# A two-component mixture fit re-laid with (chunk, component, cluster) on the partitions and TensorE forming logits and moments

### What does this kernel compute?

```python
v5 = jnp.einsum('bchw,ck->bkhw', x, soh / jnp.maximum(scnt, 1.0)[None, :])   # x: 8,256,64,64 after a strided conv
wa = v5.reshape(b, K, h * w).transpose(0, 2, 1)
mu, var = _gmm_fit(wa)
...
def _gmm_fit(data):                      # b, P = 4096, k = 8
    mu = data[:, pick, :]                # first and last pixel
    var = jnp.broadcast_to(data.var(axis=1, keepdims=True) + EPS, mu.shape)
    wts = jnp.full((b, N), 1.0 / N)
    for _ in range(EM_ITERS):            # 10
        diff2 = ((data[:, :, None, :] - mu[:, None, :, :]) ** 2 / var[:, None, :, :]).sum(-1)
        logdet = jnp.log(var).sum(-1)
        logp = -0.5 * (diff2 + logdet[:, None, :] + k * log2pi) + jnp.log(wts)[:, None, :]
        resp = jax.nn.softmax(logp, axis=2)
        Nk = resp.sum(1)
        mu = jnp.einsum('bpn,bpk->bnk', resp, data) / Nk[..., None]
        ex2 = jnp.einsum('bpn,bpk->bnk', resp, data ** 2) / Nk[..., None]
        var = jnp.maximum(ex2 - mu ** 2 + EPS, EPS)
        wts = Nk / P
    return (mu, var)
...
y = sigmoid(einsum('bkn,kn->bk', box, w_conv))       # box: mu ordered by var
out = bilinear_up_x2(repeat((1 + y[:, slabel]) * x, 2, axis=1) * w_up) + sx
# then bias, 2x FIR upsampling, leaky ReLU, 2x FIR downsampling of all 512 channels
```

### What does the change do?

The data now lie as (chunk of 512 pixels, component, cluster) on the 128 partitions: 8 x 2 x 8, each cluster mean present once for each component, with 512 pixels along the row. The means go as they are from one bank to `data`. ScalarE squares data minus mu in one pass with a bias for each partition; four matmuls with the squares as weights form the logits with pixels on the partitions, a fifth adds the offsets. After the softmax over two components, four matmuls with a transposed copy of data and its squares (`feat`) as weights form the moments, a mask takes each partition's own set, and a matmul folds the chunks together. Small VectorE operations pick each partition's own value. Behind the rounds the parameters are spread to rows again with one more matmul.

```diff
@@ -60,8 +59,17 @@
     parts["ident"] = np.eye(P, dtype=np.float32)
     parts["fold"] = (p[:, None] % 32 == p[None] % 32).astype(np.float32)
     parts["slot"] = (p[:, None] % 32 == np.arange(K)[None]).astype(np.float32)
-    parts["first_row"] = np.broadcast_to((p[:, None] == 0).astype(np.float32), (P, P))
-    parts["last_row"] = np.broadcast_to((p[:, None] == P - 1).astype(np.float32), (P, P))
+    c, n, k = p // (N * K), p // K % N, p % K
+    sets = np.arange(SETS)
+    own_set = (sets[None] == p[:, None] // K).astype(np.float32)
+    parts["same_k"] = (k[:, None] == k[None]).astype(np.float32)
+    parts["set_half"] = (0.5 * own_set).astype(np.float32)
+    parts["set_eighth"] = (own_set / K).astype(np.float32)
+    parts["set_norm"] = (-0.5 * np.log(2 * np.pi) * own_set).astype(np.float32)
+    parts["own_chunk"] = ((sets[None, None] // N == c[:, None, None]) & (np.arange(2)[None, :, None] == n[:, None, None])).astype(np.float32).reshape(P, -1)
+    parts["own_n"] = (sets[None] % N == n[:, None]).astype(np.float32)
+    parts["ends"] = np.stack([(p // K == 0), (p // K == SETS - 1)], axis=1).astype(np.float32)
+    parts["first_sets"] = (np.arange(N * K)[None] == p[:, None]).astype(np.float32)
...
                 ohn = ohn_pad[:, :, 0:K]
-                sohp = sb("sohp", [P, CB, 32])
+                sohp = sb("sohp", [P, CB, 2, 32])
...
@@ -453,36 +456,23 @@
 
                     def means_of(k):
 
-                        q, h = divmod(k, 2)
                         pe.wait_ge(own_ready, 2 * (k + 1))
-                        for c in (2 * h, 2 * h + 1):
-                            px = q * QPX + c * QUARTER
-                            for cb in range(CB):
-                                mm = pe.matmul(bank[4 + q][32 * c:32 * (c + 1), 0:QUARTER], sohp[:, cb, :], own_px[:, cb, px:px + QUARTER],
-                                               start=(cb == 0), stop=(cb == CB - 1), skip_group_check=True)
-                        if h == 1:
+                        q, half = divmod(k, 2)
+                        for cb in range(CB):
+                            mm = pe.matmul(bank[4][32 * q:32 * (q + 1), :], sohp[:, cb, half, :], own_px[:, cb, k * CHUNK_PX:(k + 1) * CHUNK_PX],
+                                           start=(half == cb == 0), stop=(half == cb == 1), skip_group_check=True)
+                        if k == CHUNKS - 1:
                             mm.then_inc(mean_mm, 1)
-
-                    def turn_means(q):
-
-                        pe.wait_ge(mean_copied, q + 1)
-                        for x in range(QUARTER // P):
...
-                            mm = pe.transpose(bank[4 + q][:, QUARTER + x * P:QUARTER + (x + 1) * P], cm[q][:, x * P:(x + 1) * P], ident)
-                        mm.then_inc(mean_turned, 1)
 
                     pe.wait_ge(soh_ready, 2)
                     for k in range(4):
                         means_of(k)
                     own_groups(60, 63)
-                    turn_means(0)
-                    turn_means(1)
                     means_of(4)
                     means_of(5)
                     conv_chunk(ALL - 1)
-                    turn_means(2)
                     means_of(6)
                     means_of(7)
-                    turn_means(3)
 
...
 
-                    def copy_means(q):
-                        act.wait_ge(mean_mm, q + 1)
...
@@ -537,18 +516,11 @@
                     act.wait_ge(cl_copied, 2)
                     nc.scalar.activation(cl_dev, cl, ACT.Square, bias=cl_neg[:, 0:1],
                                          accum_out=spread[:, 0:1]).then_inc(cl_spread, 1)
-                    own_out(5)
-                    copy_means(0)
-                    copy_means(1)
-                    own_out(6)
-                    copy_data(0)
-                    copy_data(1)
-                    copy_means(2)
-                    own_out(7)
-                    copy_data(2)
-                    copy_means(3)
-                    copy_data(3)
-                    act.wait_ge(data_ready, NQ)
+                    for k in (5, 6, 7):
+                        own_out(k)
+                    act.wait_ge(mean_mm, 1)
+                    nc.scalar.activation(data[:], bank[4][:], ACT.Copy, accum_out=stat[:, 2:3]).then_inc(data_ready, 1)
+                    act.wait_ge(data_ready, 1)
...
                     chain(v.tensor_scalar(cnt1[:], bank[7][:, 0:K], 1.0, None, ALU.max))
                     chain(v.reciprocal(cnt1[:], cnt1[:]))
-                    v.tensor_tensor(sohp[:, :, 0:K], soh[:], cnt1[:, None, :].to_broadcast([P, CB, K]), ALU.mult).then_inc(soh_ready, 1)
+                    for half in range(2):
+                        ins = v.tensor_tensor(sohp[:, :, half, 16 * half:16 * (half + 1)].rearrange("p b (n k) -> p b n k", n=N),
+                                              soh[:, :, None, :].to_broadcast([P, CB, N, K]),
+                                              cnt1[:, None, None, :].to_broadcast([P, CB, N, K]), ALU.mult)
+                    ins.then_inc(soh_ready, 1)
                     v.wait_ge(soh_ready, 2)
                     v.wait_ge(wc_loaded, 16)
...
+                sq = sb("sq", [P, CHUNK_PX])
+                dev = sb("dev", [P, 1])
+                mean = sb("mean", [P, 1])
+                feat = sb("feat", [P, 4, CHUNKS, 2, K])
...
@@ -931,19 +924,38 @@
                         mm = pe.transpose(bank[5][0:K, j * P:(j + 1) * P], soh[:, j, :], ident)
                     mm.then_inc(soh_mm, 1)
 
-                    pe.matmul(bank[0][:, 0:K], const("first_row"), data[:, :, 0], start=True, stop=True)
-                    pe.matmul(bank[0][:, K:NK], const("last_row"), data[:, :, G_PX - 1], start=True, stop=True)
+                    for j in range(4):
+                        mm = pe.transpose(bank[3][:, j * P:(j + 1) * P], data[:, j * P:(j + 1) * P], ident)
+                    mm.then_inc(turned, 1)
                     pe.wait_ge(moments, 1)
-                    pe.matmul(bank[1][:, 0:K], ones[:], sums[:, 0, 0:K], start=True, stop=True).then_inc(moments_mm, 1)
-                    pe.wait_ge(moments, 2)
-                    pe.matmul(bank[2][:, 0:K], ones[:], sums[:, 0, K:2 * K], start=True, stop=True).then_inc(moments_mm, 1)
+                    pe.matmul(bank[4][:, 0:3], const("same_k"), stat[:], start=True, stop=True).then_inc(moments_mm, 1)
+                    pe.wait_ge(devs_summed, 1)
+                    pe.matmul(bank[1][:, 0:1], const("same_k"), dev[:], start=True, stop=True).then_inc(moments_mm, 1)
+                    pe.wait_ge(feat_ready, 2)
                     for r in range(EM_ITERS):
 
-                        pe.wait_ge(summed, 2 * r + 2)
-                        pe.matmul(bank[3][:, 0:N * (2 * K + 1)], ones[:], sums[:].rearrange("p n f -> p (n f)"),
-                                  start=True, stop=True).then_inc(total, 1)
+                        pe.wait_ge(squared, r + 1)
+                        pe.wait_ge(set_w_ready, r + 1)
+                        for j in range(4):
+                            pe.matmul(bank[0][:, j * SETS:(j + 1) * SETS], sq[:, j * P:(j + 1) * P], set_w[:],
+                                      start=(j == 0), stop=False, skip_group_check=True)
+                        pe.wait_ge(set_off_ready, r + 1)
+                        pe.matmul(bank[0][:, 0:4 * SETS], ones[:], set_off[:, None, :].to_broadcast([P, 4, SETS]),
+                                  start=False, stop=True, skip_group_check=True).then_inc(logp_mm, 1)
+                        pe.wait_ge(resp_ready, r + 1)
+                        for j in range(4):
+                            mm = pe.matmul(bank[1][:, 0:SETS], feat[:, j].rearrange("p c s k -> p (c s k)"), resp[:, j, :],
+                                           start=(j == 0), stop=(j == 3))
+                        mm.then_inc(sums_mm, 1)
+                        pe.wait_ge(resp_summed, r + 1)
+                        pe.matmul(bank[3][:, 0:N], ones[:], resp_n[:], start=True, stop=True).then_inc(count_mm, 1)
+                        pe.wait_ge(own_sums_ready, r + 1)
+                        pe.matmul(bank[2][:, 0:2 * SETS], const("same_k"), own_sums[:].rearrange("p s c -> p (s c)"),
+                                  start=True, stop=True).then_inc(fold_mm, 1)
                         if r == 5:
                             lin(0)
+                    pe.wait_ge(rows_set, 1)
+                    pe.matmul(bank[4][:, 0:2 * N * K], ones[:], rows_in[:].rearrange("p v s -> p (v s)"), start=True, stop=True).then_inc(rows_out, 1)
                     pe.wait_ge(yb_ready, 1)
                     pe.matmul(bank[0][:, 0:C], y_b[:], soh_t[:], start=True, stop=True).then_inc(gate_mm, 1)
...
                     nc.scalar.preload_act_table_set("natural_log_exp_and_others")
+                    act.wait_ge(mean_ready, 1)
+                    nc.scalar.activation(sq[:], data[:], ACT.Square, bias=mean[:, 0:1], scale=-1.0, accum_out=dev[:]).then_inc(devs_summed, 1)
```

(214 more changed lines are left out.)

20 lines of the change are left out of this document (1 added, 19 removed).

### What does the profiler show before the change?

The page is one execution under the profiler, slowest core; times in us unless marked ns, Lnnn a source line. Parts: engine busy times, 40 slices in busy tenths (PEclk is TensorE's granted clock), DMA queues, the critical chain, the costliest instruction groups (busy, mean ns, idle before and its releaser), DMA issues.

```text
span 1548.0 us, 32139 instructions; the slowest of 8 cores (1537.9 to 1548.0 us)
## 1 busy us (share of the span) xinstructions
PE 1414.5 (91%) x11547; PEld 1229.6 (79%) x11547; DVE 998.1 (64%) x2091; ACT 834.0 (54%) x1715; POOL 618.3 (40%) x967
## 2 busy tenths in 40 slices
PE   3999992019999999999999999999999999999998
PEld 0445431019999999999999999999999999999998
DVE  1224516877776776777777677777777777776775
ACT  0111011116666666666666666666666666666665
POOL 2640000114444444444444444444444444444451
PEclk9998996559999999999999999999999999999999
DMA  8998975001222222222222222222222222222111
GB/s 272 340 332 298 322 283 136 7 0 42 62 62 62 62 70 69 67 63 62 62 63 62 63 62 62 62 63 62 72 70 75 72 65 62 63 62 62 35 28 42
DMA packets 129308, 150.15 MB, mean 97 GB/s; under 512 B 37504, under 2 KB 103040, under 8 KB 120960
## 3 DMA queue, kind: packets, MB, share of 16 engines
q1 hardware_dynamic: 129152, 148.10, 32.4%
HBM read 110.33 MB, written 37.75 MB: 96 GB/s over the span
## 4 chain that ended last, share of the span: by engine, by line
PE 78%; DVE 3%; issue 2%; ACT 1%; POOL 0%; DVEq 0%; POOLq 0%
PE bank L978 30%; PE twin L956 12%; PE bank L988 12%; PE bank L966 12%; PE twin L966 12%; DVE prod L1148 0%; PE bank L926 0%; PE bank L927 0%; DVE sums L1152 0%; DVE maha L1135 0%; DVE wdiff L1131 0%; DVE diff L1122 0%; ACT sq L1021 0%; PE bank L943 0%; POOL lift L900 0%
## 5 line engine op out<-in xcount | busy, mean ns | idle before, releaser
L978 PE MATMUL bank<-down_t,leaky 128*128 128x128 f32 x4096 | 498.3, 275 | 0.2 <-DVE leaky L1212 0.2
L978 PEld LDWEIGHTS bank<-down_t,leaky 128*128 128x128 f32 x4096 | 478.9, 191 | 0.5 <-issue 0.3
L907 POOL TENSOR_TENSOR x_l<-x_sum,x_h 128x256 fp32r<-128x256 f32 x256 | 187.4, 732 | 656.1 <-ACT x_h L1044 656.1
L1212 DVE SCALAR_TENSOR_TENSOR leaky<-twin,slope_t 128x512 f32<-128x512 f32 x256 | 177.1, 692 | 308.0 <-ACT slope_t L1057 308.0
L1050 ACT ACTIVATE dn_h<-bank 128x512 fp32r<-128x512 f32 x256 | 153.3, 599 | 299.6 <-PE bank L978 299.6
L1219 DVE TENSOR_TENSOR up_l<-twin,up_h 128x512 fp32r<-128x512 f32 x256 | 177.0, 691 | 42.3 <-ACT up_h L1038 12.5
L1038 ACT ACTIVATE up_h<-twin 128x512 fp32r<-128x512 f32 x256 | 153.3, 599 | 57.4 <-PE twin L956 57.2
L1203 DVE SCALAR_TENSOR_TENSOR x_sum<-lift,coef,img 128x128 f32<-128x128 f32 x512 | 180.9, 394 | 0.0
L1212 DVE SCALAR_TENSOR_TENSOR leaky<-bank,slope_t 128x512 f32<-128x512 f32 x256 | 177.1, 692 | 0.6 <-ACT slope_t L1057 0.6
L1225 DVE TENSOR_TENSOR dn_l<-bank,dn_h 128x512 fp32r<-128x512 f32 x256 | 174.2, 681 | 1.6 <-ACT dn_h L1050 1.6
L1057 ACT ACTIVATE slope_t<-bank 128x512 f32<-128x512 f32 x256 | 153.5, 599 | 27.9 <-PE bank L966 0.7
(11 more groups left out here) (223 smaller groups left out, 2338.8 us busy)
## 6 DMA issues: line engine op xcount, KB each, us to landing
rows<-in_x_first SPq DMA_DIRECT2D x32, 1024.0 KB, 23.2
rows<-in_x_own SPq DMA_DIRECT2D x32, 1024.0 KB, 13.6
out<-res SPq DMA_DIRECT2D x64, 512.0 KB, 3.6
low<-conv_dram SPq DMA_DIRECT2D x64, 128.0 KB, 4.0
conv_dram<-own_px SPq DMA_DIRECT2D x8, 512.0 KB, 13.2
img<-in_x_own SPq DMA_DIRECT2D x32, 0.5 KB, 7.2
cst<-in_consts SPq DMA_DIRECT2D x1, 447.0 KB, 6.4
filter_at<-in_consts SPq DMA_DIRECT2D x1, 256.0 KB, 17.5
```

The costliest lines, as they stand in the source:

```text
L907: nc.gpsimd.tensor_tensor(x_l[u % 3][:], x_sum[u % 3][:], x_h[u % 3][:].bitcast(F32), ALU.subtract).then_inc(x_low, 1)
L978: mm = pe.matmul(d1_acc[u % 2][:, at:at + W], leaky[u % 2][k][:, i, j * P:(j + 1) * P], down_t[:, k, :], start=(k == j == i == 0), stop=(k ...
L1212: v.scalar_tensor_tensor(out=leaky[u % 2][k][:].rearrange("p i h -> p (i h)"), in0=u2_acc[k][:], scalar=GAIN, in1=slope_t[k][:], op0=ALU.m ...
```

### How long did it take before?

| what | value |
|---|---|
| median of 3 runs | 1550.47 us (1548.85 to 1550.57) |
| profiled execution | 1549.91 us |
| span of its slowest core | 1548.0 us (cores 1537.9 to 1548.0) |
| PE busy | 1414.5 us, 91% |
| PEld busy | 1229.6 us, 79% |
| DVE busy | 998.1 us, 64% |
| ACT busy | 834.0 us, 54% |
| POOL busy | 618.3 us, 40% |
| granted TensorE clock over 40 slices of 38.7 us | 9998996559999... (9 in all others) |

### Did it help?

New time over old: 0.9979, so close to no change.

The changed kernel takes 1546.37 us (median of 16 runs, 1545.70 to 1549.60) against 1550.47 us, a ratio of 0.9979 with a 95% interval of 0.9971 to 0.9987. Its profiled execution took 1545.71 us.

What follows compares the result with a forecast made beforehand. The prediction took one serial chain through TensorE, VectorE and ScalarE, ahead of the long resampling stage, to count in full: 1550.5 + 6.3 - 11 = 1546 us, leaned to 1545 us, range 1525 to 1555.

Steps and rivals of the forecast that it cites:

- small lean on a possible faster clock: Whole kernel: forecast set slightly below the sum of 1546 us, at 1545 us, since TensorE is busy over half of each round.
- Means, +6 us: Cluster means ahead of the mixture: sixteen nearly serial matmuls take about 13.5 us, partly paid back; mixture starts some 6 us later.
- Rounds, -11 us: Ten mixture rounds: VectorE passes replaced by nine matmuls, a round 8.1 us instead of about 9.2, 11 us less over ten.
- The way to the other side: Mixture rounds: clock stays at 0.5, batch matmuls hardly overlap, 0.55 us each, round 9.1 us, kernel 1556 us; slower had chance 0.15.
- about 1527 us: Mixture rounds: granted clock back at 1.0 instead of 0.5 takes off about 1.9 us more a round; no chance of its own.
- Set-up, -1 us: Mixture set-up ahead of the rounds: shorter, returning 1 us.
- Behind the rounds, +1.3 us: After the ten rounds: gathering the mixture's parameters costs 1.3 us.

### Why was the prediction right in its total and wrong in its largest term?

The forecast was 1545 us, made of a mixture start 6 us later, a set-up 1 us shorter, rounds 11 us shorter, 1.3 us more behind them, and a small lean on a possible faster clock. Measured: 1546.37 us, ratio 0.9979: faster, clear of noise. The total agrees in good part by luck, as the terms show.

**The main cause.** The gain is small for two reasons. Each of the ten rounds of the mixture fit lost 4.9 us of long VectorE passes, but TensorE went from 0.65 to 5.2 us of it, at a granted clock of 0.5: a plain round went from 9.13 to 8.61 us, ten rounds from 91.8 to 86.9 us. And the new layout of the cluster means cost 6.0 us ahead of them (18.9 to 24.9 us from the first mean matmul to the start of the second block), more than the rounds gained. What is left comes from a shorter set-up (2.5 us) and a last stage shorter by 1.6 us, against 1.2 us for gathering the parameters. The mean span over the cores of the profiled executions fell from 1543.1 to 1540.8 us, by 2.4 us; the time of the slowest core fell by 4.1 us in the medians. The second block starts up to 7 to 10 us apart on the cores of one execution, so which core is slowest, and by how much, is in part chance.

**Means, +6 us: right, and for the reason given; two of its parts were off and cancelled.** The forecast was that the matmuls of the cluster means, no longer spread over four groups of 32 output rows, would run nearly one after another. So they did: 32 matmuls of 256 columns over four groups became 16 of 512 that queue, four at a time, on one. In the changed kernel four such matmuls take 3.62 us:

```profile
237.92 3.62 PE L462 MATMUL bank<-own_px,sohp 128*32 128x512 f32 x8
```

With the same matmuls issued in pairs on different groups, eight took 3.63 us and the stretch to the end of the convolution went from 20.18 to 14.75 us, in a kernel that took 1540.5 us. The forecast had the new matmuls at 13.5 us (they took 12.6) and the old ones at 4.4 us (they took 5.1: the rows it was read from end at 236 us, within the last of them), and counted on about 3 us back from the dropped transposes and copies, of which the transposes gave 1.5: 12.6 - 5.1 - 1.5 is the 6.0 us measured.

The Trainium skill, "TensorE: Matmul & The Clock Gate", in "Part 3: Packing small matmuls", says that a matmul with fewer than 128 output rows (M) leaves most of the array idle and that several can run at once at different tile positions. The trace agrees: 3.63 us for eight matmuls on two groups of output rows, 3.62 us for four on one.

**Rounds, -11 us: wrong by a factor of two; this is the term that was mis-sized.** The forecast was 8.1 us a round, in place of 9.2; measured are 8.61 us for a plain round of the slowest core:

| part of a round | forecast | measured |
|---|---|---|
| parameters to the first logit matmul | 0.8 | 1.11 |
| logits and offsets | 2.25 | 2.38 |
| softmax | 1.6 | about 1.7 |
| moments | 1.85 | 1.89 |
| count and fold | 0.7 | 0.93 |
| picks and mean | 0.5 | 0.6 |
| handovers | 0.4 | in the rows above |

The batches of four were sized well: 1.86 to 1.89 us, 0.47 us a matmul. The way to the other side that the forecast named, matmuls of a batch that hardly overlap at 0.55 us each and 1556 us in all, did not come about. Short of the mark were the small VectorE steps between them: the variance, its reciprocal and the weights take four operations and 1.1 us, for which TensorE waits, where the forecast had 0.8 us for squares and weights. The fold was charged alone, but stands behind the count on the same engine (0.41 + 0.53 us). Besides, splitting and interpolating the first low-resolution rows adds about 1 us in all to three of the ten rounds (one took 9.11 us). It did so before too, so it was in the 9.2 us that the forecast started from (a plain round took 9.13) and not in its 8.1. Half a microsecond in each round and this one make up the 6 us that are missing. Small terms of 0.1 to 0.3 us come ten times, and the gain was a difference of two sums of 8 to 9 us.

**The clock.** The forecast left open whether the busier TensorE would get its full clock back, 1.9 us a round. It did not: from 250 us to the end of the rounds the clock read 0.50 although TensorE was busy 5.2 to 7.6 of 10 us. The lean from a sum of 1546 to 1545 us, made for this, did not come true. With eight extra matmuls in each wait of TensorE, whose results nobody reads, the clock fell to 0.50 during the first round, in which they still left TensorE idle for 0.74 us ahead of the moments; behind the fall TensorE was busy 10.00 of 10.00 us and the clock stayed at 0.50 (86.0 us for ten rounds). With fifteen it stayed at 1.00, a round took 6.50 us, ten took 65.8 us and the kernel 1524.5 us in one execution, beside 1549.3 us for the kernel before on that chip. The forecast of "about 1527 us" for that case was close. The Trainium skill names, in "TensorE: Matmul & The Clock Gate", "What's actually happening", two states, 1.2 GHz when idle and 2.4 GHz when busy. The trace agrees on the two levels (0.50 and 1.00), but with TensorE busy 10.00 in 10.00 us the upper one did not come back, except for 3.4 us on one core, and there the measurement decides.

**What a batch is made of.** With the operands of the two batches of four rounded so that each matmul is one record instead of two, and nothing else changed, a batch took 1.0 instead of 1.87 us, ten rounds 69.9 us and the kernel 1528.8 us. The idle time before the moments' batches hardly changed (17.5 against 18.1 us in ten rounds). A batch is therefore its records, one every 0.22 us at the lower clock and two for each fp32 matmul. That the weight load is what lasts in them was not tried by itself; it is read from the profile, where weight loads fill 17.8 of the 18.9 us of the moments' batches.

**Set-up, -1 us: too small, measured -2.5.** The four VectorE passes over 256 elements for mean and variance became one ScalarE pass of 0.72 us with its sum, and the transposes took 0.60 us beside it. The forecast does not say which of these it counted. This and the rounds' miss, 1.5 and 6 us, pull in opposite directions.

**Behind the rounds, +1.3 us: right (+1.2).**

**Last stage, not forecast, -1.6 us.** This is the stretch from `coef`, the gate's coefficients, through the 256 pairs of channels. It was not the clock coming back sooner: that happened 10.1 us behind coef in the changed kernel and 9.8 us before (mean of the 8 cores), and at the fifth leaky ReLU operation after coef the changed kernel is 0.3 us later (17.33 against 17.06 us on one core) and gains its time evenly afterwards. In 1100 us of that stage, first before, then after, with the length, the busy time of PE, PEld, DVE, ACT and POOL, the granted clock, the DMA share and the GB/s:

```profile
400.00:1500.00 1100.00, 1100.00 (x8071) 1035.49 (x8071) 781.70 (x1444) 726.04 (x1472) 516.04 (x823) 1.00 0.24 63
400.00:1500.00 1100.00, 1100.00 (x8079) 1033.56 (x8079) 782.34 (x1445) 728.21 (x1474) 518.12 (x826) 1.00 0.23 63
```

TensorE is busy throughout at full clock in both and gets through 0.1% more matmuls. The program of this stage is the same; all five kernels derived from the changed one show it too (1204.7 to 1206.8 us against 1207.8). Its tiles lie at other addresses, which was not tried by itself. The cause stays open.

So the total came out within 1.4 us of the forecast because the misses cancelled, and that was luck: rounds +6, set-up -1.5, last stage -1.6, and the rest in the scatter between cores, as the slowest core fell by 4.1 us where the mean over the cores fell by 2.4.

### What carries over to other kernels?

Before moving element passes of a serial loop to TensorE, count its weight loads: a matmul with 16 columns and 128x128 fp32 weights cost two of them here, 0.44 us at the granted clock of 0.50 that these rounds had, and it was the rounding to one load or the clock that decided this loop (69.9 or 65.8 against 86.9 us), not the vector work taken away. Issue matmuls with 32 output rows alternately on different groups of rows; here the order in which consecutive ones went to the same group took twice as long (3.62 us for four against 3.63 us for eight). In a chain of ten rounds list every handover and one-column operation from a row before taking the difference of two large sums.

### What did the runs show of the hardware that was not expected?

- TensorE busy 10.00 us in 10.00 us can run at a granted clock of 0.50: so it did with eight extra matmuls of 256 columns in each wait of a round, once the clock had fallen in the first round. With fifteen in each wait it read 1.00 in every stretch of the rounds. The busy share of the profile alone does not tell the clock.
- Weight loads follow the granted clock: eight loads with their matmuls took 1.86 us at 0.50 and 1.04 us at 1.00 in the same kernel.
- Four matmuls on one group of output rows followed by four on the next overlapped by a quarter (5.37 us for eight, where four take 3.62 us); strict alternation between the two made the overlap complete (3.63 us for eight).
